# Products that take turns over PSUM banks in a two-layer residual kernel

**Trace summary.** The page is one execution under the profiler, slowest core; times in us unless marked ns, Lnnn a source line. Parts: engine busy times, 40 slices in busy tenths (PEclk is TensorE's granted clock), DMA queues, the critical chain, the costliest instruction groups (busy, mean ns, idle before and its releaser), DMA issues.

```text
span 1081.9 us, 12976 instructions
## 1 busy us (share of the span) xinstructions
PE 1038.2 (96%) x4843; PEld 856.7 (79%) x4843; DVE 540.9 (50%) x725; ACT 417.6 (39%) x638; POOL 68.7 (6%) x62
## 2 busy tenths in 40 slices
PE   3669999999999999999999999999999999999997
PEld 3566888878887888878887888878888788878886
DVE  6876344464445544473445644374444645354333
ACT  4655333353225332353334533254233543244231
POOL 3600000000000000000000100001000100000000
PEclk9898999999999999999999999999999999999999
DMA  5921010020000200020100200010100201000001
GB/s 177 231 64 36 1 40 1 1 78 14 25 0 0 78 19 19 0 78 0 39 0 0 78 19 19 0 48 29 39 0 0 78 1 38 0 0 40 1 1 39
DMA packets 23172, 35.94 MB, mean 33 GB/s; under 512 B 4046, under 2 KB 11018, under 8 KB 22122
## 3 DMA queue, kind: packets, MB, share of 16 engines
q1 hardware_dynamic: 23146, 35.62, 10.8%
HBM read 27.14 MB, written 8.47 MB: 33 GB/s over the span
## 4 chain that ended last, share of the span: by engine, by line
PE 92%; DVE 3%; DMA 2%; ACT 1%; issue 0%; SPq 0%; DVEq 0%; ACTq 0%
PE ring L1242 17%; PE ring L1243 17%; PE ring L1244 17%; PE ring L1311 8%; PE down L1242 7%; PE down L1243 7%; PE down L1244 7%; PE td L1243 2%; PE td L1244 2%; PE td L1242 2%; PE ring L1272 1%; PE down L1366 1%; PE ring L1259 1%; DMA stage<-in_L_cond_W_gate 1%; DVE b L805 1%
## 5 line engine op out<-in xcount | busy, mean ns | idle before, releaser
L1242 PE MATMUL ring<-xT_hi,wgs_hi 128*128 128x512 f32 x704 | 278.3, 395 | 0.6 <-DVE silu L1082 0.6
L1243 PE MATMUL ring<-xT_lo,wgs_hi 128*128 128x512 f32 x704 | 274.6, 390 | 0.0
L1244 PE MATMUL ring<-xT_hi,wgs_lo 128*128 128x512 f32 x704 | 274.2, 389 | 0.0
L1082 DVE TENSOR_TENSOR silu<-silu,ring 128x512 f32<-128x512 f32 (+1 forms) x88 | 60.5, 687 | 259.0 <-PE ring L1311 257.5
L673 ACT CAST act_hi<-silu 128x512 fp32r<-128x512 f32 (+1 forms) x88 | 54.6, 620 | 264.6 <-DVE silu L1082 264.6
L1242 PEld LDWEIGHTS ring<-xT_hi,wgs_hi 128*128 128x128 f32 x704 | 132.6, 188 | 30.2 <-issue 2.0
L1244 PEld LDWEIGHTS ring<-xT_hi,wgs_lo 128*128 128x128 f32 x704 | 132.1, 188 | 28.1
L1243 PEld LDWEIGHTS ring<-xT_lo,wgs_hi 128*128 128x128 f32 x704 | 132.3, 188 | 26.5
L1242 PE MATMUL down<-wds_hi,act_hi 128*128 128x512 f32 (+1 forms) x352 | 138.5, 394 | 0.0
L1243 PE MATMUL down<-wds_lo,act_hi 128*128 128x512 f32 (+1 forms) x352 | 137.3, 390 | 0.0
L1244 PE MATMUL down<-wds_hi,act_lo 128*128 128x512 f32 (+1 forms) x352 | 137.2, 390 | 0.0
(11 more groups left out here) (186 smaller groups left out, 1176.1 us busy)
## 6 DMA issues: line engine op xcount, KB each, us to landing
toep<-kernel_rows SPq DMA_DIRECT2D x32, 256.0 KB, 3.8
x_in<-in_x SPq DMA_DIRECT2D x28, 256.0 KB, 3.4
out_x<-resid SPq DMA_DIRECT2D x7, 1024.0 KB, 4.5
stage<-in_L_cond_W_gate SPq DMA_DIRECT2D x10, 256.0 KB, 4.0
stage<-in_L_cond_W_up SPq DMA_DIRECT2D x10, 256.0 KB, 4.5
stage<-in_L_cond_W_down SPq DMA_DIRECT2D x10, 256.0 KB, 5.1
resid<-in_x SPq DMA_DIRECT2D x1, 1024.0 KB, 7.3
out_x<-resid SPq DMA_DIRECT2D x4, 256.0 KB, 2.2
```

The lines of the kernel that those rows point to most:

```text
L1082: dve.tensor_tensor(silu, silu, self.bank(t, ("u", fc))[0:rows, 0:tok], ALU.mult)\
L1242: pe.matmul(out, lh, rh, start=start, stop=False)
L1243: pe.matmul(out, lh, rl, start=False, stop=False)
L1244: return pe.matmul(out, ll, rh, start=False, stop=stop)
```

**Old kernel.**

- time, median of 3 runs (lowest to highest): 1085.85 us (1083.92 to 1087.52)
- profiled execution: time, span: 1083.73 us, 1081.9 us
- granted TensorE clock, mean: 0.987
- TensorE matmul (PE): 1038.2 us, 96%
- TensorE weight load (PEld, beside PE): 856.7 us, 79%
- VectorE (DVE): 540.9 us, 50%
- ScalarE (ACT): 417.6 us, 39%
- chain that ended last: PE 92%, DVE 3%, DMA 2%, ACT 1%

**Computes.**

```python
x = x + conv(x * mask, kernel(log_dt, C, log_A_real, A_imag), D) * mask
def lora_add(base, inp, A, B):
    t = einsum('bri,bni->bnr', A[idx], inp)
    return base + einsum('bor,bnr->bno', B[idx], t) * 0.5
gate = lora_add(einsum('bnh,fh->bnf', x, W_gate), x, A_gate, B_gate)
up   = lora_add(einsum('bnh,fh->bnf', x, W_up), x, A_up, B_up)
act  = silu(gate) * up
x = x + lora_add(einsum('bnf,hf->bnh', act, W_down), act, A_down, B_down)
```

**Modification.** In the stacked variant, which these inputs take, the chunk's gate and up banks are both taken at its start, and each matmul of gate is followed by its counterpart of up. The two banks are reported full together at the end of the chunk. Down's matmuls go over the channel banks in the same manner, one matmul each in turn. The order of sums within a bank stays as it was, as do chunk 0 and the first tile's chunk 1, which have code of their own.

```diff
+        def alternate(parts):
+
+            for left, right in ((0, 0), (0, 1), (1, 0)):
+                last = [pe.matmul(out, l[left], r[right], start=start and left + right == 0, stop=stop and left == 1)
+                        for out, l, r, start, stop in parts]
+            return last
+
...
         def gate_up(t, fc):
             pe.wait_ge(sem("wg_ready"), FC * t + split_place(fc) + 1)
+            if not self.stacked:
+                for m in range(2):
+                    weights_part(t, fc, m)
+                    lora_part(t, fc, m)
+                return
+            s, (first, n) = fc % 2, features(fc)
+            banks = [take(t, (kind, fc))[:, 0:tok] for kind in "gu"]
+            for k in range(KC):
+                parts = [slice(m * L + k * P, m * L + (k + 1) * P) for m in range(2)]
+                alternate([(banks[m], (self.wgs_hi[:, s, parts[m]], self.wgs_lo[:, s, parts[m]]),
+                            (self.xT_hi[:, k, :], self.xT_lo[:, k, :]), k == 0, False) for m in range(2)])
+            for o, lows in enumerate((self.low_hi, self.low_lo)):
+                last = [pe.matmul(banks[m][0:n, :], self.b[m][o][:, first:first + n], lows[m][:, 0, :],
+                                  start=False, stop=o == 1) for m in range(2)]
             for m in range(2):
-                weights_part(t, fc, m)
-                lora_part(t, fc, m)
+                last[m].then_inc(sem("ring_full"), 1)
...
-            for j in channels:
-                part = slice(j * B, (j + 1) * B)
-                last = product(self.down_ps[j][:, :], (self.act_hi[0:n, s, part], self.act_lo[0:n, s, part]),
+            last = alternate([(self.down_ps[j][:, :], tuple(a[0:n, s, j * B:(j + 1) * B] for a in (self.act_hi, self.act_lo)),
                                (self.wds_hi[0:n, s, 0:L], self.wds_lo[0:n, s, 0:L]), fc == 0, False)
+                              for j in channels])
             if ht - 1 in channels:
-                last.then_inc(sem("down_done"), 1)
+                last[-1].then_inc(sem("down_done"), 1)
```

**Effect.** The kernel now needs 3.8% more time.

| | before | after |
|---|---|---|
| time, median (lowest to highest) | 1085.96 us (1083.92 to 1087.52), 4 runs | 1126.27 us (1123.56 to 1129.87), 4 runs |
| ratio, 95% interval | | 1.0381, 1.0356 to 1.0406 |
| profiled execution: time, span | 1083.73 us, 1081.9 us | 1129.87 us, 1128.1 us |
| granted TensorE clock, mean | 0.987 | 0.977 |

The page of the changed kernel: busy time and share of each engine, and the clock in 40 slices (tenths).

What follows compares the result with a forecast made beforehand. TensorE, busy 96% of the span, was taken to bound the kernel. 1085.85 + 18 (tile boundaries) + 13 (chunks behind a convolution) + 2 (late silu) gave about 1119 us, range 1108 to 1127.

Steps and rivals of the forecast that it cites:

- No gain from turns: TensorE's matmuls in gate, up and down: no shorter distance expected from switching banks; three products take 0.68 us either way.
- The other side: Gate, up and down: alternate banks hide about 11 ns per product, giving back 36 us, to 1083 us; faster: 0.05.
- The waits: Up's bank at chunk start: 2.6 us at seven tile boundaries, 18 us; about 0.6 us at 21 chunks, 13 us.
- The late silu: Last transposed heads of a tile wait for a bank behind silu: 0.3 us, seven times, 2 us.
- The cost of the turns: Gate, up and down: a switch at each product should cost nothing, as down's switch per three does.

**Why the prediction named the cause and stopped short of the size.**

**The main cause: up's PSUM bank is waited for at the start of a chunk.** With three ring banks that bank is the one used three places earlier, and it is not yet free at each tile boundary nor behind a convolution. The kernel before, in its old order, with this wait alone moved to the front, took 1120.48 us beside 1084.93; the changed kernel with the old order in only the four chunks of a tile that wait took 1087.90 us. So the wait alone, with what the clock does behind it, makes 35.6 of the 41.3 us by which the changed kernel is slower (0.0381 of 1084.93); without it 3.0 us are left.

**No gain from turns: right.** The prediction argued that down had already switched banks at every third matmul, at the same 0.227 us as gate, which stayed in one bank. With a switch at every matmul the distance within gate, up and down is again 0.227 us, and the kernel with down's turns alone took 0.9991 of the time before (0.9974 to 1.0008). The other side, a fixed part of 11 ns saved at each matmul, did not come. (The figures that it was worked out from, 0.68 us for three matmuls of 512 columns and 0.52 us for three of 384, give 13 ns and some 44 us instead of 36, so the time there should have been 1075 us and not 1083.)

**The waits: right in place and size.** Predicted were 2.6 us at seven boundaries and 0.6 us at 21 chunks; the trace shows 2.57 and 0.57 us, some 2.7 and 0.6 with the slower first matmuls behind them, 19 and 13 us in all (18 and 13 predicted). The late silu at the last transposes of a tile cost 0.2 us of the 0.3 expected. These places could be read from the trace of before, since the instruction that frees the bank could be timed there, and it did not move.

**The step that failed: the sum ended with the waits,** as if TensorE went on at the same rate after each. In the profiled execution it went on at its lower clock behind five of the seven boundaries. Behind each of those five the mean granted clock of 6.6 us was 0.74 to 0.75, and such a tile took 1.5 us longer (131.3 to 131.4 us instead of 129.8): 7.5 us that no term stood for. With TensorE kept busy through the same boundary by ten matmuls of no use, the lower level did not come back in the execution that was profiled, each tile took 129.8 to 129.9 us, and the median was 1120.29 us, 4.8 us less than the changed kernel by the ratios. The cost of the turns, put at nothing, was a small term too: 0.05 us for each chunk, in the adapter product and down behind gate and up in turns, some 3 us in all; its cause is open.

So the forecast of 1119 us was 7 us short of the 1126.27 us measured. The waits and the late silu took 33.4 us of the 40.3 between the medians, about the 33 forecast; the 3 us of the chunks leave some 4 us for the clock. That is less than the 7.5 us of the profiled execution, which was the slowest of the four (1129.87 us, mean clock 0.977 against 0.982 to 0.984); how many boundaries lost the clock in the other three, no trace shows. The median lies just inside the stated 1108 to 1127, but the ratio of 1.0381 puts the change at 1127.2 us of the time that the forecast began with (1124.5 to 1129.9 by its interval), just outside. The range reached 8 us above the sum, but named nothing that would fill them; the clock and the chunks did.

The Trainium skill tells of this under "HAM oscillation — how this bites in real kernels" (TensorE: Matmul & The Clock Gate): waits between bursts of matmuls can let the clock gate drop, and the burst behind then pays for it at half rate. This trace agrees: 2.40 us without a matmul, then 0.43 us a matmul instead of 0.227. In that section's example the waits are longer and each of them is followed by the lower rate; here it was five of seven.

**What to carry to other kernels.**

Work that takes turns over two buffers must own both from its start: before interleaving, look up which instruction frees the second buffer at each of its takes, and where that ends beside the first matmul. Here the interleaving had nothing to hide, since matmuls in one bank already followed each other at the same distance as across banks, and two rows of down beside two of gate showed it beforehand. When a wait on TensorE is priced, price the clock behind it too: the lower clock added 7.5 us to 19 us of waits at the boundaries of the profiled execution, the slowest of four.

**What the hardware showed beyond that.**

An idle stretch of 2.40 us on TensorE was enough for the granted clock to fall, but not each time: behind five of seven equal ones in the profiled execution of the changed kernel, behind two of seven of 2.48 us in that of the kernel before with up's wait alone moved to the front, and behind none of the 21 of 0.3 to 0.4 us in either. So one kernel's tiles differ by 1.5 us with nothing in the program to tell them apart.
